# Two 42-feature tails of a GLU in one stationary tile

**Profiler page.** How to read it: one execution, slowest core, us unless ns; L and a number is a source line. 1 busy time by engine, 2 the same in 40 slices (tenths; PEclk the granted TensorE clock), 3 DMA queues, 4 the chain that set the end, 5 groups by cost and what they waited for, 6 DMA issues and landing times.

```text
span 1115.5 us, 23136 instructions
## 1 busy us (share of the span) xinstructions
PE 987.8 (89%) x8128; PEld 902.6 (81%) x8128; DVE 856.0 (77%) x1804; ACT 564.6 (51%) x1015; POOL 588.1 (53%) x407
## 2 busy tenths in 40 slices
PE   0849999998999999998844999999999998999993
PEld 0647877877888887887634999999999998999992
DVE  4566889888788988876544788888888887888880
ACT  3254444444545454452413666656666665666650
POOL 6153656464665646434322355566555554555663
PEclk9969999999999999999866999999999999999997
DMA  7862020111102010002004366666666655666642
GB/s 249 200 153 70 1 72 26 43 55 39 58 8 70 10 58 23 19 17 91 16 25 133 133 177 184 166 185 193 190 167 186 168 172 174 174 180 164 194 107 27
DMA packets 51944, 122.04 MB, mean 109 GB/s; under 512 B 9725, under 2 KB 36108, under 8 KB 43681
## 3 DMA queue, kind: packets, MB, share of 16 engines
q1 hardware_dynamic: 32193, 101.26, 28.8%
q0 software_dynamic: 19680, 19.82, 10.1%
HBM read 90.65 MB, written 33.36 MB: 111 GB/s over the span
## 4 chain that ended last, share of the span: by engine, by line
PE 65%; DVE 12%; issue 8%; DMA 6%; POOL 5%; ACT 4%; SPq 0%; DVEq 0%; ACTq 0%; POOLq 0%
PE bank L1135 60%; DMA W<-w 3%; POOL out L507 2%; DMA out<-yw,meta 2%; DVE sm L871 2%; DVE pl L975 2%; PE bank L1402 1%; PE bank L1393 1%; ACT xnh L545 1%; DVE W1l L1088 1%; DVE kT L965 1%; PE bank L1376 1%; PE bank L1283 1%; DVE small L989 1%; DVE small L766 1%
## 5 line engine op out<-in xcount | busy, mean ns | idle before, releaser
L737 ACT ACTIVATE he<-bank,B 128x308 f32<-128x308 f32 x256 | 132.0, 516 | 160.7 <-PE bank L1135 153.1
L507 POOL DMA_INDIRECT out<-yw,meta x96 | 169.6, 1767 | 35.9 <-issue 29.2
L1113 DVE CAST heh<-he 128x308 fp32r<-128x308 f32 x256 | 138.4, 540 | 60.9 <-ACT he L737 60.4
L1135 PE MATMUL bank<-xeh,W1h 128*128 128x308 f32 x512 | 166.0, 324 | 14.0 <-DVE xel L1083 7.0
L500 POOL TENSOR_TENSOR W2l<-W,W2h 128x1024 fp32r<-128x1024 f32 x32 | 99.9, 3123 | 119.8 <-ACT W2h L718 119.8
L1135 PE MATMUL bank<-xel,W1h 128*128 128x308 f32 x512 | 157.7, 308 | 0.0
L1135 PE MATMUL bank<-xeh,W1l 128*128 128x308 f32 x512 | 157.6, 308 | 0.0
L1135 PE MATMUL bank<-heh,W2h 128*128 128x308 f32 x512 | 156.4, 305 | 0.8 <-DVE yT L1100 0.8
L1135 PE MATMUL bank<-hel,W2h 128*128 128x308 f32 x512 | 156.3, 305 | 0.0
L1135 PE MATMUL bank<-heh,W2l 128*128 128x308 f32 x512 | 156.2, 305 | 0.0
L1115 DVE TENSOR_TENSOR hel<-he,heh 128x308 fp32r<-128x308 f32 x256 | 122.9, 480 | 8.8
(11 more groups left out here) (192 smaller groups left out, 2411.7 us busy)
## 6 DMA issues: line engine op xcount, KB each, us to landing
W<-w SPq DMA_DIRECT2D x64, 1024.0 KB
xe<-pl SPq DMA_DIRECT2D x1, 10062.0 KB
xr<-xe SPq DMA_DIRECT2D x32, 314.4 KB
pe_tab<-positions SPq DMA_DIRECT2D x8, 512.0 KB, 4.4
out<-hf SPq DMA_DIRECT2D x8, 512.0 KB, 3.2
out<-yw,meta POOLq DMA_INDIRECT x96, 4.7
Win<-w_in SPq DMA_DIRECT2D x1, 1364.0 KB
xe<-pl,slot POOLq DMA_INDIRECT x64
```

The source lines that it names most:

```text
L507: pool.indirect_dma_start(out, bass.IndirectOffsetOnAxis(ap=meta[b][0:SR[j], j, 0:1].bitcast(i32), axis=0), yw[0:SR[j], j, :], None, compu ...
L737: act.activation(he[:, m % 2, :], bank[m % 4][:, 0:C], ACT.Gelu, bias=B1_col(e, m)).then_inc(h1_taken, 1)
L1113: dve.tensor_copy(heh[b][:, m, :], he[:, m % 2, :]).then_inc(heh_set, 1)
L1135: return pe.matmul(o, l, r, start=start, stop=stop, skip_group_check=loose)
```

**Old kernel.**

| | before |
|---|---|
| time, median of 3 runs | 1116.29 us (1113.68 to 1119.57) |
| the profiled execution's own time | 1117.17 us |
| its span in the trace | 1115.5 us |
| TensorE busy | 987.8 us (89%) |
| VectorE busy | 856.0 us (77%) |
| ScalarE busy | 564.6 us (51%) |
| GpSimd busy | 588.1 us (53%) |
| chain that ended last: TensorE, VectorE, issue | 65%, 12%, 8% |
| mean granted TensorE clock | 0.956 of full speed |

**Task.**

```python
HID = int(D_MODEL * 4.0 * (2.0 / 3.0))        # 682 = 5 * 128 + 42
x2 = _ln(x, norm2_w, norm2_b)
uv = x2 @ w_in + b_in                          # (tokens, 256) @ (256, 2 * 682)
u, g = jnp.split(uv, 2, axis=-1)
x = x + (jax.nn.silu(u) * g @ w_out + b_out)   # (tokens, 682) @ (682, 256)
```

**Modification.** Both tails of the input product now lie in one stationary tile `Wtailh`/`Wtaill`: columns 0 to 41 hold the tail of u, columns 64 to 105 that of the gate, the other columns are zero. One product writes both to bank 5. ScalarE reads partitions 0 to 41, VectorE partitions 64 to 105, with a copy of the gate's bias on these partitions (`vtail`). The low part of the tail's product goes to rows 64 to 105 of `prodh` itself, with the tail's output weights repeated on the same rows, so that one matmul does high by high and low by high; a second does high by low on 42 rows. The bias stands in rows 126 (high) and 127 (low) against two rows of ones. Both kinds of tile are set up once, in the first step.

```diff
@@ -31,7 +31,8 @@
 SR = [min(SP_, C - j * SP_) for j in range(SJ)]
 ROW = D + 2
 EPS = 1e-5
-BROW = 64
+TW = HID - (NH - 1) * P
+BROW = P - 2
 NN = J
 DUMP = CP
 
@@ -95,6 +96,7 @@
 
         const = sb("const", [P, K_ALL])
         vec = sb("vec", [P, V_ALL])
+        vtail = sb("vtail", [P, V_ALL])
         row = sb("row", [P, 2, D])
         gb = sb("gb", [P, E])
         B1 = sb("B1", [P, E, MF])
...
+        Wtailh, Wtaill = (sb(n, [P, KD, P], f32r) for n in ("Wtailh", "Wtaill"))
+        two_ones = sb("two_ones", [P, 1])
...
@@ -331,9 +335,12 @@
             sp.dma_start(Win[:, :, :], w_in.rearrange("(k p) n -> p k n", p=P)).then_inc(in_ffn, 16)
             full = HID // P
             sp.dma_start(Wout[:, 0:full, :], w_out[0:full * P, :].rearrange("(k p) n -> p k n", p=P)).then_inc(in_ffn, 16)
-            sp.wait_ge(strict_set, 1)
-            sp.dma_start(Wout[0:HID - full * P, full, :], w_out[full * P:HID, :]).then_inc(in_ffn, 16)
-            sp.dma_start(Wout[BROW:BROW + 1, full, :], rows[2:3, :]).then_inc(in_ffn, 16)
+            sp.wait_ge(strict_set, 2)
+            sp.dma_start(vtail[64:64 + TW, :], vecs[0:TW, :]).then_inc(in_tail, 16)
+            for r in (0, 64):
+                sp.dma_start(Wout[r:r + TW, full, :], w_out[full * P:HID, :]).then_inc(in_ffn, 16)
+            for r in (BROW, BROW + 1):
+                sp.dma_start(Wout[r:r + 1, full, :], rows[2:3, :]).then_inc(in_ffn, 16)
             sp.dma_start(emptyrow, empty.rearrange("p j n -> p (j n)")).then_inc(in_empty, 16)
             sp.dma_start(B1[:, :, :], b1).then_inc(in_moe, 16)
             sp.dma_start(B2[:, :, :], b2).then_inc(in_moe, 16)
@@ -563,7 +570,7 @@
                     wait(act, u_full, NH * p + j + 1)
                     wait(act, prodl_set, NH * p + max(j - 1, 0))
                     w = HW[j]
-                    act.activation(su[0:w, j % 2, :], bank[4][0:w, :], ACT.Silu,
+                    act.activation(su[0:w, j % 2, :], bank[4 + j // (NH - 1)][0:w, :], ACT.Silu,
                                    bias=vec[0:w, V_BU + j:V_BU + j + 1]).then_inc(u_taken, 1)
 
                 def ph(j):
@@ -654,11 +661,13 @@
                 take_ret(3)
                 if not second:
 
-                    act.wait_ge(in_ffn, 64)
+                    act.wait_ge(in_ffn, 96)
                     for k in range(KD):
                         act.activation(Winh[:, k, :], Win[:, k, :], ACT.Copy).then_inc(winout_high, 1)
                     act.activation(Wouth[:, 0:NH - 1, :], Wout[:, 0:NH - 1, :], ACT.Copy).then_inc(winout_high, 1)
-                    act.activation(Wouth[0:BROW + 1, NH - 1, :], Wout[0:BROW + 1, NH - 1, :], ACT.Copy).then_inc(winout_high, 1)
+                    act.activation(Wouth[:, NH - 1, :], Wout[:, NH - 1, :], ACT.Copy).then_inc(winout_high, 1)
+                    for x in (Wtailh, Wtaill):
+                        act.activation(x[:, :, :], Win[:, :, 0:P], ACT.Copy, scale=0.0).then_inc(wtail_set, 1)
                 u(5)
                 take_tok(3)
                 squares(3)
@@ -666,11 +675,11 @@
                 if not second:
 
                     act.wait_ge(winout_low, KD + 2)
-                    for x in (prodh, prodl):
-                        act.activation(x[32:BROW, NH - 1, :], qT[32:BROW, 0, :], ACT.Copy, scale=0.0)
-                    act.activation(prodl[BROW:BROW + 1, NH - 1, :], qT[BROW:BROW + 1, 0, :], ACT.Copy, scale=0.0)
-                    act.activation(prodh[BROW:BROW + 1, NH - 1, :], qT[BROW:BROW + 1, 0, :], ACT.Identity, scale=0.0,
-                                   bias=1.0).then_inc(ones_row_set, 1)
+                    act.wait_ge(strict_set, 6)
+                    act.wait_ge(wtail_set, 6)
+                    act.activation(prodh[32:64, NH - 1, :], qT[32:64, 0, :], ACT.Copy, scale=0.0)
+                    act.activation(prodh[96:P, NH - 1, :], qT[96:P, 0, :], ACT.Identity, scale=0.0,
+                                   bias=two_ones[96:P, :]).then_inc(ones_row_set, 1)
                 if ahead:
                     normed(s + 1, 1 - par)
                     xT(s + 1)
@@ -754,11 +763,14 @@
 
         @block.vector
         def _(dve):
-            dve.memset(Wout[32:BROW, NH - 1, :], 0.0).then_inc(strict_set, 1)
+            dve.memset(Wout[:, NH - 1, :], 0.0).then_inc(strict_set, 1)
+            dve.memset(vtail[:, :], 0.0).then_inc(strict_set, 1)
             dve.memset(vz[:, :, :], 0.0).then_inc(strict_set, 1)
             dve.wait_ge(in_small, 16 * 5)
             dve.tensor_copy(strict[:, :], const[:, K_STRICT:K_IOTA]).then_inc(strict_set, 1)
             dve.tensor_copy(tokf[:, :], tok0).then_inc(strict_set, 1)
+            dve.tensor_tensor(two_ones[:, :], const[:, K_ID + P - 1:K_ID + P], const[:, K_ID + P - 2:K_ID + P - 1],
+                              ALU.add).then_inc(strict_set, 1)
             dve.wait_ge(consts_set, 4)
 
             def stats(x, st, mv, done, n_bn):
@@ -850,8 +862,14 @@
                     if not second:
                         return
                     w = HW[j]
-                    wait(dve, g_full, NH * p + j + 1)
+                    wait(dve, g_full, (NH - 1) * p + min(j + 1, NH - 1))
                     wait(dve, u_taken, NH * p + j + 1)
+                    if j == NH - 1:
+                        t = slice(64, 64 + TW)
+                        dve.wait_ge(in_tail, 16)
+                        dve.scalar_tensor_tensor(su[0:TW, j % 2, :], bank[5][t, :], vtail[t, V_BGL + j:V_BGL + j + 1],
+                                                 su[0:TW, j % 2, :], ALU.add, ALU.mult).then_inc(prod_set, 1)
+                        return
                     dve.scalar_tensor_tensor(su[0:w, j % 2, :], bank[5][0:w, :], vec[0:w, V_BGL + j:V_BGL + j + 1],
                                              su[0:w, j % 2, :], ALU.add, ALU.mult).then_inc(prod_set, 1)
 
@@ -860,7 +878,8 @@
                         return
                     w = HW[j]
                     wait(dve, prodh_set, NH * p + j + 1)
-                    dve.tensor_tensor(prodl[0:w, j, :], su[0:w, j % 2, :], prodh[0:w, j, :].bitcast(f32),
+                    low = prodh[64:64 + TW, j, :] if j == NH - 1 else prodl[:, j, :]
+                    dve.tensor_tensor(low, su[0:w, j % 2, :], prodh[0:w, j, :].bitcast(f32),
                                       ALU.subtract).then_inc(prodl_set, 1)
 
                 def mask(c):
@@ -948,9 +967,22 @@
 
                     for n, (low, raw, high) in enumerate([(Winl[:, k, :], Win[:, k, :], Winh[:, k, :]) for k in range(KD)] + [
                             (Woutl[:, 0:NH - 1, :], Wout[:, 0:NH - 1, :], Wouth[:, 0:NH - 1, :]),
-                            (Woutl[0:BROW + 1, NH - 1, :], Wout[0:BROW + 1, NH - 1, :], Wouth[0:BROW + 1, NH - 1, :])]):
+                            (Woutl[:, NH - 1, :], Wout[:, NH - 1, :], Wouth[:, NH - 1, :])]):
                         dve.wait_ge(winout_high, n + 1)
                         dve.tensor_tensor(low, raw, high.bitcast(f32), ALU.subtract).then_inc(winout_low, 1)
+                    dve.wait_ge(wtail_set, 2)
+                    for r, c in ((0, (NH - 1) * P), (64, HID + (NH - 1) * P)):
+                        dve.tensor_copy(Wtailh[:, :, r:r + TW], Winh[:, :, c:c + TW].bitcast(f32)).then_inc(wtail_set, 1)
+                        dve.tensor_tensor(Wtaill[:, :, r:r + TW], Win[:, :, c:c + TW], Winh[:, :, c:c + TW].bitcast(f32),
+                                          ALU.subtract).then_inc(wtail_set, 1)
+                    dve.wait_ge(winout_low, KD + 2)
+                    last_rows = slice(96, P)
+                    dve.tensor_scalar(Wouth[last_rows, NH - 1, :], Wouth[last_rows, NH - 1, :].bitcast(f32),
+                                      const[last_rows, K_STRICT + P - 1:K_STRICT + P], None, ALU.mult).then_inc(brow_set, 1)
+                    dve.wait_ge(brow_set, 1)
+                    dve.scalar_tensor_tensor(Wouth[last_rows, NH - 1, :], Woutl[last_rows, NH - 1, :].bitcast(f32),
+                                             const[last_rows, K_ID + P - 1:K_ID + P], Wouth[last_rows, NH - 1, :].bitcast(f32),
+                                             ALU.mult, ALU.add).then_inc(brow_set, 1)
                 if ahead:
                     head_norm(s + 1, 1 - par)
                 glu(5)
@@ -1128,7 +1160,7 @@
         @block.tensor
         def _(pe):
             pe.wait_ge(in_small, 16 * 5)
-            pe.wait_ge(strict_set, 4)
+            pe.wait_ge(strict_set, 6)
             pe.wait_ge(consts_set, 4)
 
             def mm(o, l, r, start, stop, loose=False):
@@ -1203,6 +1235,13 @@
                         else:
                             wait(pe, lg_taken, p)
                     wait(pe, u_taken, NH * p + j)
+                    if j == NH - 1:
+                        pe.wait_ge(wtail_set, 6)
+                        wait(pe, prod_set, NH * p + j)
+                        for k in range(KD):
```

(22 more changed lines are left out.)

**Predicted.** TensorE was taken to set the pace in the eight attention and GLU steps. Keeping 1.3 us per step gave 10.4 us, less 2 us of set-up and last-step costs: 8.4 us faster, 1108 us, range 1102 to 1114.

**Outcome.** Run time went up by 1.2%.

The changed kernel took 1129.22 us (median of four, 1121.98 to 1138.26), and the kernel before 1117.84 us beside it: a ratio of 1.0118, 95% interval 1.0077 to 1.0159 (the two medians alone divide to 1.0102). A later measurement of the same two kernels gave 1124.56 against 1117.21 us, 1.0067 (1.0046 to 1.0087). The change is slower in both, by 11.4 and by 7.4 us between the medians. The profiled execution took 1129.54 us, its span is 1127.9 us.

The account below looks back on a forecast made before the run.

Parts of the forecast that it names:

- The merged input product saves 1.4 us a step.: Input product of each attention and GLU step: two tail products become one, 12 matmuls become 6, 1.4 us per step.
- The output product saves one 0.12 us matmul per token tile, 0.47 us a step.: Output product of each step: one of three tail matmuls dropped for each of four token tiles, 0.47 us per step.
- The silu, multiply, copy and subtract chain, begun after the merged product, holds the output product.: Every step: chain delays output product, VectorE falls 1.5 us further behind, gain eaten, 1119 us; slower given 0.05.
- the way to the other side: Strongest counter-case, every step: late silu chain holds the output product, eats the gain, leaves 1119 us; slower given 0.05.
- TensorE then waits for `an`, so only 1.0 to 1.1 of 1.6 us are kept.: Next group's transposes, each step: TensorE free about 323.8 waits until about 324.4, keeping 1.0 to 1.1 of 1.6 us.
- If the next steps find VectorE late again, less.: Following steps: VectorE, 77% busy, may be late again and reduce the 1.3 us per step; no size given.
- Set-up 1.5 us, last step half a microsecond.: Once-only costs: 1.5 us charged for set-up, half a microsecond where the last merged product waits for the gate bank.
- the forecast of 1.3 us a step: Net gain kept per attention and GLU step after the wait for `an`, 10 us in all over eight steps.

**Why the prediction was wrong.**

I forecast 1108 us, 8 us faster; the kernel became slower, by 7.4 us in one measurement and 11.4 us in the other. The main cause is a matmul of 42 rows between matmuls of 128, twice in each half of the output product, and beside it, at about the same price, a wait of the output product for the tail's silu, which the change made late and needless. In the trace the starts around the 42-row matmul are 0.21 and 0.31 us apart where the others are 0.12. With 106 rows in that matmul the starts went back to 0.12 and the kernel took 1120.8 us, 1.0013 of the kernel before in place of 1.0067. And the kernel before, given the same 42 rows and nothing else, took 1127.6 us, 1.0071. Both directions show it. With the wait alone lowered the changed kernel took 1118.7 us, 0.9997, and with both edits 1113.5 us, 0.9949. Some 1.4 us of what each of the two edits won alone is a higher granted clock in one stretch near the end (1.00 against 0.65 over twelve matmuls of the last attention).

Step by step:

- *The merged input product saves 1.4 us a step.* Right: 1.33 us, from 2.83 to 1.50 us.
- *The output product saves one 0.12 us matmul per token tile, 0.47 us a step.* This step failed. I had priced a matmul by its columns alone and took the matmul that stayed to cost as much as its 65-row forerunner. It came with a new row count, and each half became longer: 4.82 us against 4.32, and 4.75 against 4.20. That is 1.05 us a step lost, where 0.47 was to be won: 1.5 us off per step, 12 us over eight. With 106 rows the halves took 4.15 and 4.08 us, so the saving was there, at 0.29 us a step.
- *The silu, multiply, copy and subtract chain, begun after the merged product, holds the output product.* I had this only as the way to the other side and put it at nothing in the sum; that failed too. The real wait was a simpler one. The output product waits for all six silus, because the last of them used to read bank 4, which the output product overwrites. The merged tail sits in bank 5, so the wait protects nothing, but the last silu now comes later: the gap ahead of the output product went from 0.13 to 0.94 us. With that wait for five silus only, the kernel took 1118.7 us, 0.9997 of before. I did not look for waits whose reason the change had removed.
- *TensorE then waits for `an`, so only 1.0 to 1.1 of 1.6 us are kept.* This mechanism did not show in the changed kernel, where TensorE came late by itself (`an` ended at 328.11, the transposes began at 329.31). It showed once both costs were gone: the transposes began 0.41 us after the last output matmul.
- *If the next steps find VectorE late again, less.* I gave this no number. The wait for VectorE's gate product already stood in the profile before, 6.5 us in five steps. With both the 42 rows and the needless wait removed (1113.5 us, 0.9949 of before) it was 10.0 us in six: of 1.87 us of matmuls counted as saved per step, 0.5 us came off the step. The longer wait for VectorE took 0.7 us a step, the wait for `an` 0.3, and the rest I have not placed. So even with both costs gone the forecast of 1.3 us a step was over twice too high.
- *Set-up 1.5 us, last step half a microsecond.* The part from the eighth group's transposes of `an` to the first transposes of the experts grew by 3.7 us (143.4 to 147.1). The last step's input product grew by 1.5 us (19.56 against 18.08), as it holds both new waits, 0.9 us for the gate bank and 0.8 us for the silu, and starts with more matmuls at the lower clock; the last step's output product, with the 42 rows, grew by 1.2 us (13.25 against 12.02). Another 0.7 us lie in the rest of the eighth group's step. The set-up can't be told from scatter: the third group's transposes came at 134.0 us before and 137.2 after, but at 137.8 in the kernel before with 42 rows, which has none of the set-up, and at 133.9 in the changed kernel with 106 rows and five silus waited for, which has all of it.

The sum of one step by the rows is -1.33 (merge) + 0.81 (wait) + 0.50 + 0.55 (the two halves of the output product) - 0.6 (less waiting for VectorE) = -0.1 us, and the trace has five steps at 317.2 us against 316.5, +0.14 a step. So the gain was eaten within the step, and most of the loss that the trace can place comes from the end: 3.7 us in that last part. Of the 12.4 us by which the profiled span grew, the remaining 8 lie in the start (3.2) and in the experts (526.3 against 521.5 us), and these are not explained: the experts' stage took between 521.4 and 527.7 us among kernels that don't differ there, and repeated runs of the kernel before lay between 1113.6 and 1123.4 us.

**What to carry to other kernels.**

Price a matmul by the distance to its neighbours' starts, and when its row count changes, look at the neighbours too: rows of zeros, or of terms too small to matter, can be cheaper than a short matmul. When an operand moves to another bank or tile, go through the waits that guarded the old place and drop or lower them. Before counting time saved on a busy engine as gained, add up where it already waits for others in the same step; here, with both costs gone, VectorE took back 0.7 us of the 1.87 counted per step.

**What the runs showed of the hardware.**

A 256-column fp32r matmul cost 0.12 us with 128, 106 or 65 rows, also where one of 106 or 65 stood next to one of 128, and the starts around one with 42 rows stood 0.21 and 0.31 us apart. The weight loads show the same: in the stretch of 128 rows a load starts during the matmul ahead of its own, in the changed kernel's tail it starts with its own (weight loads of the changed kernel, same columns):

```profile
328.04 0.19 PEld L1167 LDWEIGHTS bank<-Wouth,prodh 128*128 128x128 f32 x1
328.37 0.18 PEld L1167 LDWEIGHTS bank<-Woutl,prodh 42*128 42x128 f32 x1
328.68 0.19 PEld L1167 LDWEIGHTS bank<-Wouth,prodh 128*128 128x128 f32 x1
```

The load at 328.04 belongs to the matmul at 328.16 and starts with the one before that; those at 328.37 and 328.68 start together with theirs. The Trainium skill, "TensorEngine Tiling (Array Packing)", lists row tilings of 128, 64 and 32 rows under "Available Configurations" and says under "Key Properties": "Changing tiling mode (not just tile) drains the TensorE". If a matmul of 42 rows runs in the 64-row tiling and one of 65 in the full array, that rule puts the cost where the trace has it: 65 and 106 rows 0.12 us, 42 rows up to 0.31. That the 42-row matmul changes the tiling is an assumption; no run here shows it. What lies between 42 and 65 rows was not run.
